# A perceiver block on eight cores: centred weights on the raw residual, the deviation applied to the sums by halves, and a scan that reads delta*u from PSUM

## The chip, the cores and the metric

The kernel runs on all 8 cores of one Trainium2 chip, each core with its own 4 of the 32 batch items and no exchange between cores. The metric is the device time in microseconds (us) of the slowest core, taken as the median over runs. The engines are TensorE (PE), VectorE (DVE), ScalarE (ACT), GpSimd (POOL) and SyncE (SP, which here only issues DMAs). Each has its own queue and they meet by semaphores.

## The reference, cut to what matters

All of it is float32. `_layernorm` is over the 256 channels, without gain or offset.

```python
x = x + xattn(_layernorm(x), ctx, ctx, Wq, bq, Wk, bk, Wv, bv, Wo, bo)   # 16 heads of 64, 32 queries, 257 keys
x = x + ssm(_layernorm(x), W_x, W_dt, b_dt, A_log, D, W_out, b_out)
x = x + ffn(_layernorm(x), k0, k1, k2, s0, s1, s2)                       # weights of +1 and -1, 256-1024-1024-256

def ssm(x, ...):                       # x: (32, 32, 256)
    A = -exp(A_log)                    # (256, 16)
    x_dbl = x @ W_x                    # 64 columns for delta, 16 for B, 16 for C
    delta = softplus(x_dbl[..., :64] @ W_dt + b_dt)
    dA = delta * A                     # per state n
    dA_cumsum = exp(sum of dA over the later steps)
    xs = cumsum(delta * x * B * dA_cumsum) / (dA_cumsum + 1e-12)
    y = sum over n of xs * C
    return (y + x * D) @ W_out + b_out
```

## The kernel before

A core holds 4 batch items of 32 steps, which is 128 rows: one partition per step. The program is one hand-written list of instructions per engine; nothing reorders it, and each waits by `wait_ge` on named semaphores. It has three stages.

**Attention** (to 57.7 us of the profile). Queries are multiplied with the key weights first, so scores are taken against the context itself. Eight units (`scores`, `turn_probs`, `weighted_context`) are pipelined by hand. At the end come `values(0)`, `weighted_context(6)`, two matmuls that fold the delta weights `W_x[:, :64] @ W_dt` into one `wc` (L544), the residual plus bias put into PSUM bank 2 by a matmul with the identity (L548), `weighted_context(7)`, `project(0)`, `values(1)` and `project(1)`, whose last sum is `attn_summed`.

**State space stage** (57.7 to 85.5 us). DVE takes the statistics of the rows, ACT the inverse deviation (`inverse_deviation`, L712), DVE the normalised rows `xn2`. PE is kept busy with matmuls on zeros (`keep_awake`, L401, counts in `WARM`), turns `xn2`, and multiplies `xn2T` with `wc` on top of the bias `bdt` (a one-row matmul, L558) and with the B and C columns. Softplus is DVE min, ACT Exp, ACT Ln, DVE max (L1038, L819, L821, L1042), each 256 wide; its result is `delta`. PE sums `delta` over the later steps as rows (L577) and as columns (L579); ACT copies the columns to `rT`.

The 16 states are worked in four chunks `c` of `NCH` = 4, each a tile of 128x1024. For a chunk, the exponents come from DVE (chunk 0, L1047), from PE by a matmul of `rT` with diagonal matrices (chunks 1 and 2, `decay_logs`) or from POOL (chunk 3, L369). ACT turns them into decays `w` (L829 to L838) and then, by Ln and Exp, into inverses `inv_w` (L845, L854); there are two buffers of inverses, so chunk `c` waits for the terms of chunk `c - 2` (L844). Decays times `du` = `delta * xn2` give `driven`: chunks 0 and 1 and half of 2 on DVE (L1056, L1058), the rest on POOL (L375, L377). PE multiplies `driven` with the masked B (`tri_b`, made on POOL, L355) in `numerators` (L608), into five half banks in turn (`NUM_BANK`). DVE multiplies with C and the inverse: `term` (L1065), 4 per chunk. Terms are added in pairs (DVE L1082 for chunk 0, POOL L382 for chunks 1 and 2, none for chunk 3) and PE turns them and adds them up by float32 matmuls with the identity (`turn_and_add`, L617), on top of the skip term, a matmul of the diagonal matrix of `D` with `xn2T` (L628).

**Hidden layers** (to 99.3 us). ACT copies the sum `yT`, PE multiplies it with the centred output weight onto the centred residual `x1c` (L650, L656), and the two ±1 layers follow. This stage is the same in both kernels.

## Time and profile before

| | before |
|---|---|
| median of 3 runs | 104.13 us (103.3 to 104.9) |
| the profiled execution | 103.39 us, its span 101.4 us on core 0 (99.3 to 101.4 over the cores) |
| outside the span | 1.99 us |
| busy, share of the span | PE 88%, PE weight loads 74%, DVE 64%, ACT 56%, POOL 40% |
| granted TensorE clock, mean of a core | 0.997 to 1.000 |
| DMA | 10.40 MB; hardly anything after 42 us but the output |

The span is from the first to the last instruction of the slowest core. The chain of waits is the row of work that ended last, followed back from the end; what is not on it may be moved or shortened at no effect until it gets onto it. A record of PE with float32 operands stands for half an instruction: one float32 matmul has two records, a transpose one. DVE, ACT and POOL records of the same engine overlap by their start-up, so the distance between starts is the price of one in a row.

### The profile page before, as it was taken

The page shows a single profiled execution, that of the slowest core. Times are in us where ns is not written, and L with a number is a line of the kernel's source. Part 1 is how long each engine was busy: PE and PEld are TensorE (multiplying, and loading weights), DVE is VectorE, ACT ScalarE, POOL GpSimd, SP SyncE. Part 2 cuts the span into 40 slices and gives each one's busy share as a digit, 9 for nine tenths or more (in the row PEclk, how much of TensorE's full clock was granted, in tenths as well). Part 3 has the DMA queues.
Part 4 walks back from the last instruction along what each step waited for, and adds up shares of the span by engine and source line. Part 5 has one row for each costly group of instructions (what it writes and reads, how often), then busy time and mean ns, then how long its engine had stood idle before and what let it go on. Part 6 is the DMA issues. An engine that isn't in the chain of part 4 may idle for free.

```text
span 101.4 us, 1811 instructions; the slowest of 8 cores (99.3 to 101.4 us)
## 1 busy us (share of the span) xinstructions
PE 89.4 (88%) x665; PEld 75.2 (74%) x665; DVE 64.9 (64%) x142; ACT 57.2 (56%) x132; POOL 40.5 (40%) x41
## 2 busy tenths in 40 slices
PE   5947899977999599999999999599598999999990
PEld 2226898867999499999797646346387797889980
DVE  1332293987977388978445874589999830586551
ACT  5200436795570999989995012399927802654530
POOL 3000770999993960000000371999991800000000
DMA  2699999999999891000000000000000000000001
GB/s 59 54 344 264 327 303 287 325 372 279 292 334 296 166 256 71 0 6 0 0 0 0 0 0 0 0 0 6 0 0 0 0 0 0 0 6 0 0 0 52
DMA packets 4025, 10.40 MB, mean 102 GB/s; under 512 B 561, under 2 KB 1330, under 8 KB 3506
## 3 DMA queue, kind: packets, MB, share of 16 engines
q1 hardware_dynamic: 4018, 10.30, 33.9%
q8 instruction: 5, 0.08, 0.3%
q14 instruction: 2, 0.02, 0.0%
HBM read 10.17 MB, written 0.13 MB: 102 GB/s over the span
## 4 chain that ended last, share of the span: by engine, by line
PE 65%; DVE 13%; ACT 8%; DMA 6%; issue 4%; SPq 0%; DVEq 0%
PE ps L397 22%; PE ps L677 7%; DMA wq<-in_wq 6%; PE ps L389 5%; PE ps L617 5%; PE ps L390 4%; PE ps L516 4%; PE ps L476 3%; PE ps L435 3%; PE ps L404 2%; DVE driven L1056 2%; PE ps L704 2%; DVE driven L1058 2%; PE ps L608 2%; DVE terms L1065 2%
## 5 line engine op out<-in xcount | busy, mean ns | idle before, releaser
L972 DVE SCALAR_TENSOR_TENSOR zT<-last_probs,rows,ps 128x256 f32<-128x256 f32 x16 | 7.0, 477 | 6.1 <-PE ps L397 6.1
L347 POOL TENSOR_SCALAR w<-w_raw,sign 128x2048 fp32r<-128x2048 f32 x1 | 2.0, 1970 | 20.4 <-DVE w_raw L990 20.4
L737 ACT ACTIVATE ps<-ps,neg_max 128x257 f32<-128x257 f32 x16 | 7.3, 456 | 3.4 <-DVE neg_max L946 3.4
L397 PE MATMUL ps<-pT_hi,ctx_hi 128*128 128x256 f32 x32 | 6.8, 293 | 2.7 <-DVE pT_lo L962 1.4
L404 PE MATMUL ps<-idle 128*128 128x512 bf16 x25 | 8.0, 465 | 1.2 <-DVE idle L896 1.2
L608 PE MATMUL ps<-driven,tri_b 128*128 128x256 f32 x32 | 7.5, 381 | 1.1 <-DVE driven L1056 1.1
L677 PE MATMUL ps<-h,w 128*128 128x256 f32 x64 | 8.2, 284 | 0.1
L729 ACT CAST qk_hi<-ps 128x512 fp32r<-128x512 f32 x8 | 4.2, 597 | 6.9 <-PE ps L435 6.9
L677 PEld LDWEIGHTS ps<-h,w 128*128 128x128 f32 x64 | 7.8, 188 | 0.5 <-DVE h L1101 0.3
L608 PEld LDWEIGHTS ps<-driven,tri_b 128*128 128x128 f32 x32 | 5.9, 190 | 2.7 <-issue 1.8
L758 ACT ACTIVATE w<-k,sign 128x1024 fp32r<-128x1024 uint8 x5 | 6.3, 1266 | 2.4 <-DMA k<-in_k 2.4
L962 DVE TENSOR_TENSOR pT_lo<-ps,pT_hi 128x256 fp32r<-128x256 f32 x16 | 6.0, 417 | 2.2 <-ACT pT_hi L747 2.1
L397 PEld LDWEIGHTS ps<-pT_hi,ctx_hi 128*128 128x128 f32 x32 | 5.0, 189 | 3.2 <-issue 3.1
L305 POOL CAST ctxT_hi<-ctxT_raw 128x516 fp32r<-128x516 f32 x4 | 2.5, 615 | 12.0 <-DMA ctxT_raw<-in_ctxT 12.0
L397 PE MATMUL ps<-ctxT_hi,qk_hi 128*128 128x258 f32 x32 | 7.2, 306 | 0.0
L1065 DVE SCALAR_TENSOR_TENSOR terms<-ps,bc,inv 128x256 f32<-128x256 f32 x16 | 6.5, 470 | 0.4 <-ACT inv L854 0.4
L397 PE MATMUL ps<-ctxT_lo,qk_hi 128*128 128x258 f32 x32 | 6.4, 283 | 0.0
L397 PE MATMUL ps<-ctxT_hi,qk_lo 128*128 128x258 f32 x32 | 6.4, 283 | 0.0
L397 PE MATMUL ps<-pT_hi,ctx_lo 128*128 128x256 f32 x32 | 6.4, 280 | 0.0
L397 PE MATMUL ps<-pT_lo,ctx_hi 128*128 128x256 f32 x32 | 6.3, 279 | 0.0
L747 ACT CAST pT_hi<-ps 128x256 fp32r<-128x256 f32 x16 | 5.2, 375 | 2.0 <-PE ps L476 2.0
L939 DVE TENSOR_TENSOR qk_lo<-ps,qk_hi 128x512 fp32r<-128x512 f32 x8 | 5.0, 682 | 1.9 <-ACT qk_hi L729 1.9
(156 smaller groups left out, 244.8 us busy)
## 6 DMA issues: line engine op xcount, KB each, us to landing
ctxT_raw<-in_ctxT SPq DMA_DIRECT2D x4, 258.0 KB, 10.0
wq<-in_wq SPq DMA_DIRECT2D x2, 512.0 KB, 7.3
wkT<-in_wk SPq DMA_DIRECT2D x2, 512.0 KB, 8.4
ctx_raw<-in_ctx SPq DMA_DIRECT2D x4, 256.0 KB, 10.7
wv<-in_wv SPq DMA_DIRECT2D x1, 1024.0 KB, 14.8
wo<-in_wo SPq DMA_DIRECT2D x1, 1024.0 KB, 16.8
k<-in_k SPq DMA_DIRECT2D x1, 1024.0 KB, 18.7
a_rows<-in_a_rows SPq DMA_DIRECT2D x1, 1024.0 KB, 13.9
```

Source lines behind the costliest of these rows:

```text
L389: pe.matmul(dst, lhs(0), rhs(0), start=start, stop=False)
L397: last = pe.matmul(dst, lhs[i](k), rhs[j](k), start=(n == 0), stop=(n == 5))
L404: pe.matmul(bank(b), idle[:, 0:P], idle[:], start=True, stop=True)
L608: last = pe.matmul(bank(NUM_BANK[half % len(NUM_BANK)], D, j * D), tri_b[:, c * NCH + n, :], driven[c][:, :, n, :], start=True, stop=True)
L617: last = pe.matmul(bank(c, P), part[:, c * P:(c + 1) * P], ident, start=False, stop=end)
L677: return pe.matmul(bank(H2_BANK[i], 2 * P, j * 2 * P), w1[:, c, f:f + P], parts(h1, c), start=first, stop=(c == FC - 1), skip_group_check= ...
L737: last = act.activation(exps, exps, ACT.Exp, bias=neg_max[:, u % PB, gi:gi + 1], accum_out=row_sum[:, u % PB, gi:gi + 1])
L747: act.copy(pT_hi[u % 2][:, k].rearrange("p g n -> p (g n)"), turned_place(u, k)) \
L758: act.activation(w1[:, c, :], k1[:, c, :], ACT.Identity, scale=sign1[:, 0:1], bias=sign1[:, 1:2]) \
L962: dve.tensor_tensor(pT_lo[u % 2][:, k].rearrange("p g n -> p (g n)"), turned_place(u, k), pT_hi[u % 2][:, k].rearrange("p g n -> p (g n)") ...
L972: last = dve.scalar_tensor_tensor(zT[:, c, half * H // 2:(half + 1) * H // 2, b * L:(b + 1) * L], last_probs[u % 2][:].rearrange("p (h q) ...
L1065: dve.scalar_tensor_tensor(terms[c][:, n, :].rearrange("p (c d) -> p c d", c=DC), bank(NUM_BANK[(2 * c + n // 2) % len(NUM_BANK)], D, (n % ...
```

## The change

The sums are regrouped, the result stays the same function.

- **The raw residual is turned.** The residual is added by DVE from `xb` in SBUF (`x1`), not by PE in PSUM. PE turns `x1` itself. The weight `W_x` (delta, B and C columns together, `wxT`) is centred over the channels on ACT, so the product with the raw rows equals that with the centred rows; the deviation `rstd` is applied to the sums, which are per row. `wc` is now made after `project(1)` in two halves, `wx_bc` is turned by PE between `project(0)` and `values(1)`. `xn2` and the skip row `xn2 * D` go to POOL.
- **By halves.** The sums for delta are two of 128 columns in banks 6 and 4. DVE applies `rstd` and bias (`bdt` is now a broadcast tile), and min, Exp, Ln and max run 128 wide, twice. `keep_awake` is left with 3 matmuls on zeros here.
- **The scan.** `du` is written by DVE into PSUM bank 5, and all four `driven` are on DVE, with `du` read from there. Exponents of chunks 2 and 3 come from POOL (`decay_logs` is left with chunk 1), which no longer makes `driven` nor adds terms. There are four buffers of inverses, so `logs` waits for no terms. All 16 terms are turned one by one by PE in transpose mode and added in one bank (`turn_terms`), with the skip row turned first. `x1b` and `x1c` are made later.
- **Small.** Three tiny DVE instructions on the scales move to the start of the program. `a_rows` grows from 1.0 to 1.5 MB, and `bdt` and `dskip` are broadcast loads of 128 KB on SP's queue ahead of `bout`.

```diff
-WARM = [9, 3, 9, 2, 2]
+WARM = [9, 3, 3]
...
-        NUM_BANK = [4, 5, 6, 2, 3]
+        NUM_BANK = [4, 6, 1, 2, 3]
+        DU, Y = 5, 0
+        DT_BANK, R_BANK = [6, 4], [1, 0]
...
-            pool.tensor_tensor(x1b[:], x1[:], bout[:], ALU.add).then_inc(sig["x1b_ready"], 1)
...
+            pool.wait_ge(sig["x1_ready"], 1)
+            pool.wait_ge(sig["var2_ready"], 1)
+            pool.wait_ge(sig["rstd2_ready"], 1)
+            pool.tensor_scalar(xn2[:], x1[:], mv[:, 1, 0:1], rstd[:, 1:2], ALU.subtract, ALU.mult).then_inc(sig["xn2_ready"], 1)
...
+            pool.wait_ge(sig["xn2_ready"], 1)
+            pool.tensor_tensor(skip[:], xn2[:], dskip[:], ALU.mult).then_inc(sig["skip_ready"], 1)
...
             pool.wait_ge(sig["bc_ready"], 1)
             masked_b(0)
+            masked_b(1)
...
+            pool.wait_ge(sig["rows_ready"], DC)
+            for c in range(2, CH):
+                pool.tensor_tensor(w[c][:], a_rows[:, c - 1], spread(r_rows[:].rearrange("p (c d) -> p c d", c=DC), 2, NCH),
+                                   ALU.mult).then_inc(sig["last_logs"], 1)
+            for c in range(2, CH):
                 masked_b(c)
...
-            pool.tensor_tensor(w[CH - 1][:], a_rows[:, 1], spread(r_rows[:].rearrange("p (c d) -> p c d", c=DC), 2, NCH),
-                               ALU.mult).then_inc(sig["last_logs"], 1)
...
-            pool.wait_ge(sig["w_ready"], 4)
-            pool.tensor_tensor(driven[2][:, 0], w[2][:, 0], du_wide[:, 0], ALU.mult).then_inc(sig["driven_pool"], 1)
-            pool.wait_ge(sig["w_ready"], 5)
-            pool.tensor_tensor(driven[3][:], w[3][:], du_wide, ALU.mult).then_inc(sig["driven_pool"], 1)
...
-                pool.tensor_tensor(parts_of_y[c][:], terms[c][:, 0:2], terms[c][:, 2:4], ALU.add) \
...
+            pool.wait_ge(sig["bout_in"], 16)
+            pool.tensor_tensor(x1b[:], x1[:], bout[:], ALU.add).then_inc(sig["x1b_ready"], 1)
...
-                last = pe.matmul(bank(3, D, c * D), wxdT[:, c * P:(c + 1) * P], wdt[:], start=True, stop=True)
...
-            pe.matmul(bank(2, D), ident, xb[:], start=True, stop=False)
             weighted_context(UNITS - 1)
...
             project(0)
+            pe.wait_ge(sig["wx_c_ready"], 1)
+            for c in range(DC):
+                last = pe.matmul(bank(5, 2 * NS, c * 2 * NS), wxT_c[:, c * P:(c + 1) * P],
+                                 ident_sb[0:RANK + 2 * NS, RANK:RANK + 2 * NS], start=True, stop=True)
+            last.then_inc(sig["wx_turned"], 1)
             values(1)
             project(1)
...
-            pe.matmul(bank(6, D), ones[:], bdt[:], start=True, stop=False)
-            keep_awake(WARM[2], 1)
-            pe.wait_ge(sig["xn2_ready"], 1)
+            def delta_weight(c):
+                pe.matmul(bank((3, 1)[c], D), wxT_c[0:RANK, c * P:(c + 1) * P], wdt[:], start=True, stop=True) \
+                    .then_inc(sig["wc_summed"], 1)
+            pe.wait_ge(sig["wdt_in"], 16)
+            delta_weight(0)
+            pe.wait_ge(sig["x1_ready"], 1)
             for c in range(DC):
-                last = pe.transpose(bank(0, P, c * P), xn2[:, c * P:(c + 1) * P], ident)
-            keep_awake(WARM[3], 1)
-            two(bank(6, D), lambda k: xn2T[:, k, :], lambda k: wc[:, k, :], start=False).then_inc(sig["dt_summed"], 1)
...
-            pe.matmul(bank(7, D), ident, x1b[:], start=True, stop=False)
-            keep_awake(WARM[4], 1)
+                last = pe.transpose(bank(0, P, c * P), x1[:, c * P:(c + 1) * P], ident)
+            last.then_inc(sig["x1_turned"], 1)
+            delta_weight(1)
+            pe.wait_ge(sig["rx1T_ready"], 1)
+            for k in range(DC):
+                pe.wait_ge(sig[("wc_first", "wc_second")[k]], 1)
+                for i in range(DC):
+                    last = pe.matmul(bank(DT_BANK[i], P), rx1T[:, k, :], wc[:, k, i * P:(i + 1) * P], start=(k == 0), stop=(k == 1))
+                    if k:
+                        last.then_inc(sig["dt_summed"], 1)
+            pe.wait_ge(sig["wx_ready"], 1)
+            two(bank(5, 2 * NS), lambda k: rx1T[:, k, :], lambda k: wx_bc[:, k, :]).then_inc(sig["bc_summed"], 1)
+            keep_awake(WARM[2], 7)
...
-            pe.wait_ge(sig["delta_ready"], 1)
-            pe.matmul(bank(1, D), tri_after, delta[:], start=True, stop=True).then_inc(sig["rows_summed"], 1)
+            for i in range(DC):
+                pe.wait_ge(sig["delta_ready"], i + 1)
+                pe.matmul(bank(R_BANK[i], P), tri_after, delta[:, i * P:(i + 1) * P], start=True, stop=True) \
+                    .then_inc(sig["rows_summed"], 1)
             for c in range(DC):
-                last = pe.matmul(bank(4, P, c * P), delta[:, c * P:(c + 1) * P], tri_after, start=True, stop=True)
+                last = pe.matmul(bank(3, P, c * P), delta[:, c * P:(c + 1) * P], tri_after, start=True, stop=True)
             last.then_inc(sig["r_summed"], 1)
...
-            def turn_and_add(part, end=False):
-                for c in range(DC):
-                    last = pe.matmul(bank(c, P), part[:, c * P:(c + 1) * P], ident, start=False, stop=end)
+            def turn_rows(rows, first=False, end=False):
+                for k in range(DC):
+                    last = pe.matmul(bank(Y, P, k * P), rows[:, k * P:(k + 1) * P], ident, is_transpose=True,
+                                     start=(first and k == 0), stop=end, skip_group_check=True)
                 return last
...
+            def turn_terms(c):
+                for n in range(NCH):
+                    if n < NCH - 1:
+                        pe.wait_ge(sig["term_ready"], (NCH - 1) * c + n + 1)
+                    else:
+                        pe.wait_ge(sig["terms_ready"], c + 1)
+                    last = turn_rows(terms[c][:, n, :], end=(c == CH - 1 and n == NCH - 1))
+                return last
...
             numerators(0)
             numerators(1)
+            pe.wait_ge(sig["skip_ready"], 1)
+            turn_rows(skip[:], True)
+            turn_terms(0)
             numerators(2)
...
-                pe.matmul(bank(c, P), diag_d[:, c, :], xn2T[:, c, :], start=True, stop=False)
...
-                turn_and_add(parts_of_y[0][:, i, :])
+            turn_terms(1)
             numerators(3)
...
-                last = turn_and_add(terms[CH - 1][:, n, :], end=(n == NCH - 1))
+            turn_terms(2)
+            pe.wait_ge(sig["x1b_ready"], 1)
+            pe.matmul(bank(7, D), ident, x1b[:], start=True, stop=False)
+            last = turn_terms(CH - 1)
...
+            act.activation(wxT_c[:], wxT[:], ACT.Copy, scale=-1.0 / D, accum_out=wx_mean[:]).then_inc(sig["wx_mean_ready"], 1)
...
+            act.activation(wxT_c[:], wxT[:], ACT.Identity, bias=wx_mean[:]).then_inc(sig["wx_c_ready"], 1)
...
+            act.wait_ge(sig["wx_turned"], 1)
+            act.copy(wx_bc[:].rearrange("p c n -> p (c n)"), bank(5, DC * 2 * NS)).then_inc(sig["wx_ready"], 1)
+            act.wait_ge(sig["wc_summed"], 1)
+            act.copy(wc[:, 0], bank(3, D)).then_inc(sig["wc_first"], 1)
+            act.wait_ge(sig["x1_turned"], 1)
+            act.copy(rx1T[:].rearrange("p c n -> p (c n)"), bank(0, D)).then_inc(sig["rx1T_ready"], 1)
             inverse_deviation(1)
...
+            for i in range(DC):
+                some = sp[:, i * P:(i + 1) * P]
+                act.wait_ge(sig["sp_min"], i + 1)
+                act.activation(some, some, ACT.Exp).then_inc(sig["sp_exp"], 1)
+                act.wait_ge(sig["sp_exp"], i + 1)
+                act.activation(some, some, ACT.Ln, bias=1.0).then_inc(sig["sp_ln"], 1)
...
-            layernorm(1, bank(2, D), "attn_summed", xn2[:], keep=x1[:])
...
-            dve.scalar_tensor_tensor(x1c[:], x1[:], mv[:, 1, 0:1], bout_c[:], ALU.subtract, ALU.add) \
-                .then_inc(sig["x1c_ready"], 1)
-            dve.tensor_copy(xn2T[:].rearrange("p c n -> p (c n)"), bank(0, D)).then_inc(sig["xn2T_ready"], 1)
...
-            dve.tensor_scalar(sp[:], bank(6, D), SP_CAP, None, ALU.min).then_inc(sig["sp_min"], 1)
+            dve.wait_ge(sig["attn_summed"], 1)
...
+            dve.tensor_tensor(x1[:], bank(2, D), xb[:], ALU.add).then_inc(sig["x1_ready"], 1)
+            dve.wait_ge(sig["x1_ready"], 1)
+            statistics(1, x1[:])
+            dve.wait_ge(sig["wc_summed"], DC)
+            dve.tensor_copy(wc[:, 1], bank(1, D)).then_inc(sig["wc_second"], 1)
...
+            dve.wait_ge(sig["rstd2_ready"], 1)
+            for i in range(DC):
+                v = bank(DT_BANK[i], P)
+                dve.wait_ge(sig["dt_summed"], i + 1)
+                dve.scalar_tensor_tensor(v, v, rstd[:, 1:2], bdt[:, i * P:(i + 1) * P], ALU.mult, ALU.add) \
+                    .then_inc(sig["v_ready"], 1)
+                dve.wait_ge(sig["v_ready"], i + 1)
+                dve.tensor_scalar(sp[:, i * P:(i + 1) * P], v, SP_CAP, None, ALU.min).then_inc(sig["sp_min"], 1)
             dve.wait_ge(sig["bc_summed"], 1)
-            dve.tensor_copy(bc[:], bank(5, 2 * NS)).then_inc(sig["bc_ready"], 1)
-            dve.tensor_tensor(delta[:], bank(6, D), sp[:], ALU.max).then_inc(sig["delta_ready"], 1)
+            dve.tensor_scalar(bc[:], bank(5, 2 * NS), rstd[:, 1:2], None, ALU.mult).then_inc(sig["bc_ready"], 1)
+            for i in range(DC):
+                some = slice(i * P, (i + 1) * P)
+                dve.wait_ge(sig["sp_ln"], i + 1)
+                dve.tensor_tensor(delta[:, some], bank(DT_BANK[i], P), sp[:, some], ALU.max).then_inc(sig["delta_ready"], 1)
...
-            dve.wait_ge(sig["rows_summed"], 1)
             for c in range(DC):
-                dve.tensor_tensor(w[0][:, c], a_rows[:, 0, c], spread(bank(1, P, c * P), 1, NCH), ALU.mult) \
+                dve.wait_ge(sig["rows_summed"], c + 1)
+                dve.tensor_tensor(w[0][:, c], a_rows[:, 0, c], spread(bank(R_BANK[c], P), 1, NCH), ALU.mult) \
                     .then_inc(sig["first_logs"], 1)
...
+            dve.wait_ge(sig["xn2_ready"], 1)
+            dve.wait_ge(sig["delta_ready"], DC)
...
+            dve.tensor_tensor(bank(DU, D), delta[:], xn2[:], ALU.mult).then_inc(sig["du_ready"], 1)
+            for c in range(DC):
+                dve.tensor_copy(r_rows[:, c * P:(c + 1) * P], bank(R_BANK[c], P)).then_inc(sig["rows_ready"], 1)
...
-            for c in range(2):
+            def driven_by(c):
                 dve.wait_ge(sig["w_ready"], c + 2)
-                dve.tensor_tensor(driven[c][:], w[c][:], du_wide, ALU.mult).then_inc(sig["driven_dve"], 1)
-            dve.wait_ge(sig["w_ready"], 4)
-            dve.tensor_tensor(driven[2][:, 1], w[2][:, 1], du_wide[:, 1], ALU.mult).then_inc(sig["driven_dve"], 1)
+                dve.tensor_tensor(driven[c][:], w[c][:], spread(bank(DU, D).rearrange("p (c d) -> p c d", c=DC), 2, NCH),
+                                  ALU.mult).then_inc(sig["driven"], 1)
...
-                    bc[:, col:col + 1], inv_w[c % 2][:, :, n, :], ALU.mult, ALU.mult) \
+                    bc[:, col:col + 1], inv_w[c][:, :, n, :], ALU.mult, ALU.mult) \
...
+            driven_by(0)
...
+            dve.scalar_tensor_tensor(x1c[:], x1[:], mv[:, 1, 0:1], bout_c[:], ALU.subtract, ALU.add) \
+                .then_inc(sig["x1c_ready"], 1)
+            driven_by(1)
             for c in range(CH):
+                if c == 1:
+                    driven_by(2)
+                    driven_by(3)
...
-                    dve.tensor_tensor(parts_of_y[0][:], terms[0][:, 0:2], terms[0][:, 2:4], ALU.add) \```

How the instructions moved. First PE around the turned rows, from the last four matmuls of `project(1)` to the sums over `delta` (`ps` is PSUM, `xn` is `xn2`, `x` is `x1`). Before:

```order
L516 MATMUL ps<-wo,oT 128x256 x4
L558 MATMUL ps<-bdt,ones 128x256
L404 MATMUL ps<-idle 128x512 x9
L562 MATMUL ps<-ident,xn_74 128x128 x2
L404 MATMUL ps<-idle 128x512 x2
L389 MATMUL ps<-wc,xn2T 128x256
L390 MATMUL ps<-wc,xn2T 128x256
```

and of the change:

```order
L508 MATMUL ps<-wo,oT 128x256 x4
L547 MATMUL ps<-wdt,wxT_c 128x256
L554 MATMUL ps<-ident,x_72 128x128 x2
L547 MATMUL ps<-wdt,wxT_c 128x256
L561 MATMUL ps<-wc,rx1T 128x128 x4
L381 MATMUL ps<-wx_bc,rx1T 128x32
L382 MATMUL ps<-wx_bc,rx1T 128x32
L396 MATMUL ps<-idle 128x512 x3
```

The nine matmuls on zeros between the last projection and the transposes are gone; the two halves of `wc` stand around the transposes in their place.

Then DVE in the scan, from the exponents of chunk 0 on (the numbers behind `driven`, `decay` and `terms` are those of buffers, in rising order of chunks). Before:

```order
L1047 TENSOR_TENSOR decay_81<-a_rows,ps 128x512 x2
L1049 COPY r_rows<-ps 128x256
L1056 TENSOR_TENSOR driven_87<-decay_81,du 128x1024
L1056 TENSOR_TENSOR driven_88<-decay_82,du 128x1024
L1058 TENSOR_TENSOR driven_89<-decay_85,du 128x512
L1065 SCALAR_TENSOR_TENSOR terms_91<-ps,bc,inv_83 128x256 x4
L1082 TENSOR_TENSOR part_95<-terms_91 128x512
L1065 SCALAR_TENSOR_TENSOR terms_92<-ps,bc,inv_84 128x256 x4
```

and of the change:

```order
L1053 TENSOR_TENSOR decay_80<-a_rows,ps 128x512 x2
L1058 TENSOR_TENSOR ps<-delta,xn_74 128x256
L1060 COPY r_rows<-ps 128x128 x2
L1066 TENSOR_TENSOR driven_86<-decay_80,ps 128x1024
L1083 SCALAR_TENSOR_TENSOR x1c<-x_72,mv,bout_c 128x256
L1066 TENSOR_TENSOR driven_87<-decay_81,ps 128x1024
L1074 SCALAR_TENSOR_TENSOR terms_90<-ps,bc,inv_82 128x256 x4
L1066 TENSOR_TENSOR driven_88<-decay_84,ps 128x1024
L1066 TENSOR_TENSOR driven_89<-decay_85,ps 128x1024
L1074 SCALAR_TENSOR_TENSOR terms_91<-ps,bc,inv_83 128x256 x4
```

DVE has one and a half `driven` more, `du` and `x1c` besides, and no pair of terms to add; `driven` of chunks 2 and 3 stand behind the terms of chunk 0.

Last PE behind the numerators. Before:

```order
L608 MATMUL ps<-driven_89,tri_b 128x256 x4
L628 MATMUL ps<-xn2T,diag_d 128x128 x2
L617 MATMUL ps<-ident,part_95 128x128 x4
L608 MATMUL ps<-driven_90,tri_b 128x256 x4
L617 MATMUL ps<-ident,part_96 128x128 x4
L617 MATMUL ps<-ident,terms_94 128x128 x4
L617 MATMUL ps<-ident,part_97 128x128 x4
L617 MATMUL ps<-ident,terms_94 128x128 x4
```

and of the change:

```order
L606 MATMUL ps<-ident,terms_90 128x128 x8
L597 MATMUL ps<-driven_88,tri_b 128x256 x4
L606 MATMUL ps<-ident,terms_91 128x128 x8
L597 MATMUL ps<-driven_89,tri_b 128x256 x4
L606 MATMUL ps<-ident,terms_92 128x128 x8
L631 MATMUL ps<-x1b,ident 128x256
L606 MATMUL ps<-ident,terms_93 128x128 x8
```

`numerators(3)` now stands behind the turned terms of chunk 1, and behind it come two blocks of eight transposes and the matmul of `x1b`.

## Rows read from the trace of the kernel before

**Rows 1.** The chain of waits, attention's end: start us, us, what.
```profile
49.07 1.06 PE ps L544 x4
50.12 0.63 PE ps L548 x2
50.75 1.40 PE ps L397 x12
52.15 1.73 PE ps L516 x8
```

**Rows 2.** The same chain, from the first matmul after an idle stretch.
```profile
23.47 1.65 PE ps L397 x12
```

**Rows 3.** The timeline of DVE and ACT: start, us, instructions [idle before <-releaser].
```profile
49.11 0.87 DVE L972 SCALAR_TENSOR_TENSOR zT<-last_probs,rows,ps 128x256 f32<-128x256 f32 x2 [0.64 <-PE ps L397]
57.79 0.43 DVE L900 BATCH_NORM_STATS2 stats<-ps 128x6 f32<-128x256 f32 x1 [0.37 <-PE ps L516]
58.47 0.29 ACT L715 ACTIVATE lnv<-mv,eps 128x1 f32<-128x1 f32 x1 [3.77 <-DVE mv L902]
```

**Rows 4.** The chain of waits from the statistics to the sums over delta.
```profile
58.37 2.05 PE ps L404 x9
60.42 0.23 PE ps L562 x2
...
62.85 0.42 ACT sp L819
...
63.74 0.44 DVE delta L1042
...
64.98 0.46 PE ps L579 x4
...
65.84 1.21 ACT decay L831 x2
```

**Rows 5.** The groups by line and shape on DVE, 64 to 84 us: count, busy us, mean ns.
```profile
L1065 DVE SCALAR_TENSOR_TENSOR terms<-ps,bc,inv 128x256 f32<-128x256 f32 x16 | 6.5, 470 | 0.4 <-ACT inv L854 0.4
L1056 DVE TENSOR_TENSOR driven<-decay,du 128x1024 f32<-128x1024 f32 x2 | 5.1, 2551 | 0.5 <-ACT decay L831 0.4
L1047 DVE TENSOR_TENSOR decay<-a_rows,ps 128x512 f32<-128x512 f32 x2 | 1.3, 684 | 0.9 <-PE ps L577 0.9
```

**Rows 6.** The timeline of POOL and DVE in the scan.
```profile
64.93 3.04 POOL L355 TENSOR_TENSOR tri_b<-masks,bc 128x512 f32<-128x512 f32 x3
67.92 3.35 POOL L369 TENSOR_TENSOR decay<-a_rows,r_rows 128x1024 f32<-128x1024 f32 x1
...
69.16 3.20 DVE L1056 TENSOR_TENSOR driven<-decay,du 128x1024 f32<-128x1024 f32 x1
71.23 2.29 POOL L375 TENSOR_TENSOR driven<-decay,du 128x512 f32<-128x512 f32 x1
...
73.48 2.82 POOL L377 TENSOR_TENSOR driven<-decay,du 128x1024 f32<-128x1024 f32 x1
...
75.74 1.11 DVE L1082 TENSOR_TENSOR part<-terms 128x512 f32<-128x512 f32 x1
```

**Rows 7.** The timeline of ACT: first and last of seven instructions 128x1024 in a row.
```profile
67.07 1.15 ACT L845 ACTIVATE inv<-decay,eps 128x1024 f32<-128x1024 f32 x1
...
72.87 1.05 ACT L854 ACTIVATE inv<-inv 128x1024 f32<-128x1024 f32 x1
```

**Rows 8.** The chain of waits in the scan's second half.
```profile
74.07 1.58 DVE terms L1065 x4
...
78.06 1.73 PE ps L608 x8
...
79.83 4.01 PE ps L617 x32
```

**Rows 9.** The timeline of PE, matmuls on zeros at the start.
```profile
1.19 3.88 PE L404 MATMUL ps<-idle 128*128 128x512 bf16 x9 [1.19 <-DVE idle L896]
```

**Rows 10.** A stretch of the scan: busy us (instructions) per engine, granted clock, DMA.
```profile
70.00:73.00 3.00, 1.88 (x9) 1.36 (x8) 3.00 (x2) 3.00 (x5) 3.00 (x2) 1.00 0.02 5
```

180 lines of the change are left out of this document (58 added, 122 removed).

## The prediction

> **What bounds the kernel now.** I read the granted clock of all cores first (one level throughout, no core slower than the rest), then the chain of waits, since the change lies between 49 and 84 us, and there the chain changes engine some thirty times: no engine's busy share says what an edit is worth. The chain shows three things.
>
> In the attention's end PE is on the chain all the time, also with the two matmuls of `wc` and the one of the residual [rows 1]; but `weighted_context(7)` behind them also needs DVE's `zT` of unit 6, ready at 49.11 + 0.87 = 49.98 [rows 3].
>
> From 57.79 on, one thing is done at a time. Nine matmuls on zeros hold PE until 60.42, and only then come the transposes [rows 4]. From there to the sums over `delta` each hop carries a whole 256-wide tile; `delta` is ready at 63.74 + 0.44 = 64.18 and its columns are summed at 64.98 + 0.46 = 65.44 [rows 4].
>
> In the scan DVE is the pace. `driven` takes 2551 ns on average for 1024 columns, while the exponents, with one operand in PSUM, take 684 for 512 [rows 5]. The starts tell why: DVE's second `driven` begins at 69.16 and ends at 72.36, POOL's 128x1024 ends at 71.27, so 1.09 us of the 3.20 are work. POOL's next (71.23) ends at 73.52, 1.16 after DVE's; the pair sum at 75.74 ends 0.55 after POOL's `driven` ended at 76.30 [rows 6]. Two engines that each read two SBUF tensors take turns, whole instructions at a time, and DVE's terms, with one operand in PSUM, are not touched: they keep their 1.58 for four [rows 8] beside POOL's 2.82 [rows 6]. At the end PE is behind: a numerator chunk 1.73, then 4.01 for 16 float32 matmuls that turn and add, until 83.84 [rows 8].
>
> **The change part by part.**
>
> *Attention's end: nothing.* PE loses 1.06 + 0.63 [rows 1], but `weighted_context(7)` can't start before 49.98 plus a hop of 0.14 to PE and then takes 1.65, as after any idle stretch [rows 2]: 51.77 in place of 52.15. `project(0)` 1.73 [rows 1] ends at 53.50. The two small matmuls that turn `wxT` come next: between 0 and the 0.46 of two 128-wide ones [rows 4]; I take 0.4, and the end is 53.9 against 53.88. The extra ACT work before 58 us (centring `wxT`, half as much `a_rows` again, about 2 us in all) is covered by the 3.77 us that ACT waits ahead of the deviation [rows 3]; without that cover it would come in full. The larger loads end well before they are used, and the three tiny DVE instructions at the start lie in a wait for the first weights; both cost nothing.
>
> *Turned rows and halves: -2.4.* `x1` costs DVE what a 256-wide read of PSUM costs, 0.43 [rows 3]: 58.2. PE has meanwhile made half of `wc` (half of 1.06 [rows 1], to 58.3), turns `x1` in 0.23 [rows 4] to 58.6, makes the other half to 59.1. ACT copies `wc`'s first half and the turned rows (0.37 each, estimated from 0.40 between 65.44 and 65.84 [rows 4]) to 59.06, and has the deviation 0.5 later (two tiny instructions, the first 0.29 [rows 3]), at 59.56; DVE copies the second half to 59.55. PE's four 128-wide matmuls cost half of 0.46 each: the two delta sums stand at 59.9 and 60.15. The 128-wide steps of DVE and ACT are not in the trace: between half of 0.44 and of 0.42 [rows 4], if columns were all, and the whole of it, if start-up were all. I take 0.29 and 0.33, nearer to half, since 256 columns at 0.44 and 512 at 0.64 in a row leave some 0.2 of start-up. Four DVE steps end at 61.1, ACT's four, which overlap them, at 61.9, the second half of `delta` at 62.2 (before: 64.18). PE's rows and columns, 3 x 0.23 with a hop, end at 63.05 against 65.44. Bounds: six steps in a row at 0.07 less or 0.13 more give -2.8 and -1.6.
>
> *Scan, ACT.* `rT` to 63.44, two halves 1.21 [rows 4], then eleven instructions of 1024 columns, as the inverses wait for no terms any more. Seven such take 73.92 - 67.07 = 6.85, 0.98 each [rows 7]: 64.65 + 10.8 + 0.5 for three waits of Exp on its own Ln = 75.95. The wait for terms that this removes would be followed by POOL's exponents if they were late. They are not: the 3.35 [rows 6] holds a wait for DVE's first `driven`, which ends at about 69.1, where the second begins, and the work is the 2.2 from there to 71.27; begun at 64.45, they end at 66.7 and, behind `x1c`, at 69.3, and ACT wants them at 67.7 and 69.7.
>
> *Scan, DVE: the bound.* From 62.2: exponents 1.28 (two of 0.64 in a row), `du` 0.42 once POOL's `tri_b` (1.02 each [rows 6]) is through, two copies: 64.45. `driven` from PSUM is in no row; bounds are 1.09, the net SBUF time, and 1.37, twice 684 [rows 5]. I take 1.2, as start-up comes once. `driven(0)` from 64.67 to 65.9; `x1c` reads two SBUF tensors and waits for POOL until 66.7, to 67.1; `driven(1)` 68.3; terms 0 (1.58) 69.9; `driven(2)`, `(3)` 72.3; terms 1, 2 and 3 at 73.9, 75.5, 77.1. Two `driven` and a pair sum cost DVE 5.1 [rows 5] + 1.11 [rows 6] before, four `driven` cost it 4.8 now.
>
> *Where `du` lies.* One row-based comparison bears on the choice: four `driven` from PSUM cost 4 x 0.1 more than net SBUF ones, but the two before cost 2.9 us more than net for POOL's turns. The Trainium skill, "VectorE: DVE Perf Modes", section "Rules for kernel authors", says that a matmul output may be used in place, but should be copied to SBUF first if many operations follow. Extended to `du`, which four instructions read, it would keep the tile in SBUF, and by it the sum would be 0.4 us lower on DVE without POOL beside it; the row of 3.20 us says that with POOL beside it it would be higher.
>
> *Scan, PE's end.* `numerators(3)` is queued behind the turned terms of chunk 1: 73.9 + 0.14 + 0.23 = 74.27, and 1.73 [rows 8] gives 76.0. Eight transposes at 0.115 (two in 0.23 [rows 4]) are 0.92; `x1b`, one 256-wide matmul of 0.43 (four in 1.73), then the last eight: 76.92, 77.35, 78.27. Terms 3 are there by 77.1, so PE ends the scan, at 78.27 against 83.84: **-5.57**. The hidden layers start from there and are unchanged. 2.4 of it come from the middle, 3.2 from the scan.
>
> The sum against the profiled execution: 103.39 - 5.57 = 97.8. The median of the three runs lies 0.7% above that execution, so I put the new median at 98.5.
>
> **The rivals.** What a measurement of this kernel tells from no change is about 2%, here 102.05 to 106.2.
>
> *The middle gains nothing.* Two half-wide chains with their waits cost as much as one wide one, and the deviation arrives after the sums. Against: nine matmuls on zeros (2.05) go whatever the halves do. Price: 2.0, time 100.5. Chance 0.13.
>
> *POOL's second exponents get ahead of `x1c`.* In rows 6 the waiting engine had its turn each time. If POOL's next instruction wins, `x1c` waits 2.2 longer and all of DVE behind it: 100.7. Chance 0.10.
>
> *A turned term costs as much as a matmul.* Adding in transpose mode is not in the trace; priced as an added float32 matmul (4.01 for 16, 0.25), two blocks of eight and part of a third are exposed, some 2.3 us: 100.8. Chance 0.06. Two of these three together: 102.5, chance 0.05.
>
> *Slower: the clock falls.* PE has two levels: nine matmuls of 512 columns take 3.88 us at the start [rows 9], 0.43 each or 1.2 GHz, and 2.05 at 58.37 [rows 4], 0.23 or 2.4 GHz; the granted clock reads 1.00 [rows 10]. Before, PE stays at the upper level through a stretch with 1.88 us of work in 3 [rows 10], the 16 records after it coming every 0.23 us. The change takes away ten matmuls on zeros and fills the scan with 34 transposes between waits. PE's work from `delta` on is about 0.9 + 1.8 + 6.9 + 3.9 + 0.4 = 14 us in a plan of 16; at the lower level it is 28, and the scan ends at 90, time 110. If the clock falls only with the first turned terms (69.9), 7.8 us of work become 15.6 and the scan ends at 85.5: 106. It decides if it falls before about 71. Against: matmuls take up most of the scan on the new plan, more than in the stretch of rows 10. Chance 0.05 in all, at 107. The Trainium skill, "TensorE: Matmul & The Clock Gate", Part 4: PE-mode transpose, holds that the warm state does not engage for transpose-mode work, which doesn't count as busy in the same way. It speaks for this case; no row here has a long run of transposes alone.
>
> *The change doesn't gain at all*, since something waits that I see in no row: 0.02, within 2%.
>
> **How the numbers follow.** The forecast has 0.59: its own range is 97.2 to 99.8, from the bounds of the halves (-0.4, +0.8), of `driven` (-0.3, +0.5) and the spread of the medians (0.7%). The range to the rivals of 100.5 to 100.8 leaves out only the pair and the clock, and something at the lower end: 96.9 to 101.3. Faster by over 2%: the forecast, the three single rivals and a small part of the pair, 0.90; within 2%: 0.05; slower 0.05.
>
> **What the new profile would show.** `project(1)` still ends near 57.7. The second half of `delta` is ready near 62.2, the columns summed near 63.1. `driven` has a mean of 1.1 to 1.4 us and does not wait for POOL; POOL's two exponents take 2.2 us each; one `x1c` shows a wait of a microsecond. ACT has no wait for terms. Transposes come every 0.115 us, also when they add. The last turned term is at 78 to 79, and the hidden layers take the same 17.6 us to the span's end. I am wrong on the middle if `delta` is later than 63, on the turns if `driven` stays near 2 us, on PE if a 256-wide record is over 0.4 us apart from the next.

## The result, and the profile after it

The changed kernel takes 98.43 us, the median of 4 runs (97.65 to 98.83), against 104.12 of the kernel before in the same session (4 runs, 103.3 to 104.9). The ratio is 0.947, with a 95% interval of 0.943 to 0.951: faster by 5.3%. The forecast was 98.5, the range 96.9 to 101.3. In some executions, of most kernels here, the cores of one die or of both are granted a lower clock and the time is longer; the ratios leave these out.

The head of the page of the kernel after, with the busy time of each engine:

```profile
span 96.9 us, 1775 instructions; the slowest of 8 cores (94.3 to 96.9 us)
PE 83.7 (86%) x647; PEld 72.0 (74%) x647; DVE 63.0 (65%) x147; ACT 59.1 (61%) x139; POOL 33.1 (34%) x36
```

Whole times of this kernel scatter by about 1%, because attention ends at another moment on each core and in each execution (profiled executions, before: 55.7 to 57.8 us, median 56.8; after: 56.2 to 58.7, median 57.1). What follows that moment agrees from core to core within 0.02 us, up to `yT`. So I cut each profiled execution into stages, all counted from the start of the DVE instruction that reads attention's sum (before: 57.79 [rows 3]; after, core 1: 58.69):

| stage, us | before | after | change | forecast |
|---|---|---|---|---|
| to the end of `delta`'s last step | 6.37 | 5.01 | -1.36 | -1.98 |
| from there to ACT's copy `rT` | 1.31 | 1.02 | -0.29 | -0.4 |
| scan: from there to ACT's copy `yT` | 18.41 | 14.87 | -3.54 | -3.2 |
| attention's sum to `yT` | 26.09 | 20.91 | -5.18 | -5.57 |
| `yT` to the span's end | 17.49 to 17.58 | 17.26 to 17.32 | -0.25 | 0 |

The middle gave less than forecast, the scan more. This is the middle in the kernel after, the chain of waits of core 1 (start us, us, engine and line; the `x` counts records, and L508 is the end of `project(1)`), which answers to [rows 4]:

```profile
57.79 0.86 PE ps L508 x4
58.65 0.63 PE ps L547 x2
59.28 0.37 PE ps L554 x2
59.65 0.62 PE ps L547 x2
60.27 1.02 PE ps L561 x6
...
61.41 0.37 DVE ps L1039
...
63.25 0.46 PE ps L571 x2
...
63.75 0.49 PE ps L571 x2
64.24 0.46 PE ps L574 x4
...
64.72 0.37 ACT rT L852
```

Here L547 makes the halves of `wc`, L554 turns `x1`, L561 sums towards `delta`. The profile's timeline of DVE on that core, for the copy of `wc`'s second half and both halves of `delta` (start us, us, engine, line, operation, what ended the idle time before it):

```profile
60.31 0.42 DVE L1033 COPY wc<-ps 128x256 f32<-128x256 f32 x1 [0.52 <-PE ps L547]
61.41 0.36 DVE L1039 SCALAR_TENSOR_TENSOR ps<-ps,rstd,bdt 128x128 f32<-128x128 f32 x1 [0.68 <-PE ps L561]
...
62.81 0.29 DVE L1048 TENSOR_TENSOR delta<-ps,sp 128x128 f32<-128x128 f32 x1
63.41 0.29 DVE L1048 TENSOR_TENSOR delta<-ps,sp 128x128 f32<-128x128 f32 x1 [0.30 <-ACT sp L818]
```

DVE reads the first sum 0.68 us after its copy has ended (60.73 to 61.41). That wait is about half of the middle's shortfall at `delta`; the other half lies before the copy, as the point-by-point part shows.

The scan, by line (durations in ns, min/median/max), which answers to [rows 5, 6], and POOL's exponents in the timeline:

```profile
L1066 DVE TENSOR_TENSOR driven<-decay,ps x4: 1205/1207/1220, 66.3 to 72.4; 128x1024 f32<-128x1024 f32 x4
L1083 DVE SCALAR_TENSOR_TENSOR x1c<-x,mv,bout_c x1: 1210/1210/1210, 67.4 to 67.4; 128x256 f32<-128x256 f32 x1
65.98 4.87 POOL L370 TENSOR_TENSOR decay<-a_rows,r_rows 128x1024 f32<-128x1024 f32 x2 [0.95 <-DVE r_rows L1060]
```

All four `driven` take 1.2 us, the first two beside POOL's exponents and the last two beside its `tri_b` (70.82 to 72.85); before, they took 2.55 on average. Only `x1c`, which reads two SBUF tensors, still waits for POOL. After that PE is the pace of the scan, in the chain from 69.91 on:

```profile
69.91 1.96 PE ps L597 x8
71.87 1.09 PE ps L606 x10
72.96 1.73 PE ps L597 x8
74.69 0.96 PE ps L606 x8
75.65 1.73 PE ps L597 x8
77.38 0.87 PE ps L606 x8
78.25 0.43 PE ps L631 x2
78.69 0.87 PE ps L606 x8
```

From the numerators of chunk 1 (L597) to the last turned term (L606) each piece starts where the one before it ends.

### The profile page after: what moved, and what is told of

The parts are those of the page before. It is cut to its first block, busy times and chain, and to the rows that moved or that the text cites. A ratio compares the mean times of both kernels' runs of the same rounds, so it can differ in the third digit from the quotient of the medians.

```text
span 96.9 us, 1775 instructions; the slowest of 8 cores (94.3 to 96.9 us)
## 1 busy us (share of the span) xinstructions
PE 83.7 (86%) x647; PEld 72.0 (74%) x647; DVE 63.0 (65%) x147; ACT 59.1 (61%) x139; POOL 33.1 (34%) x36
## 4 chain that ended last, share of the span: by engine, by line
PE 58%; DMA 12%; DVE 11%; ACT 7%; SPq 5%; issue 4%; DVEq 0%
PE ps L389 20%; DMA ctx_raw<-in_ctx 12%; PE ps L664 7%; PE ps L597 6%; SPq L279 5%; PE ps L606 4%; PE ps L508 4%; PE ps L468 3%; PE ps L381 3%; DVE driven L1066 2%; ACT ps L724 2%; PE ps L691 2%; PE ps L382 2%; PE ps L471 2%; PE ps L547 1%
## 5 line engine op out<-in xcount | busy, mean ns | idle before, releaser
L975 DVE SCALAR_TENSOR_TENSOR zT<-last_probs,rows,ps 128x256 f32<-128x256 f32 x16 | 7.0, 477 | 5.2 <-PE ps L389 5.2
L389 PE MATMUL ps<-pT_hi,ctx_hi 128*128 128x256 f32 x32 | 6.7, 289 | 4.0 <-issue 1.5
L597 PE MATMUL ps<-driven,tri_b 128*128 128x256 f32 x32 | 7.7, 384 | 0.7 <-DVE driven L1066 0.7
L389 PEld LDWEIGHTS ps<-pT_hi,ctx_hi 128*128 128x128 f32 x32 | 4.9, 188 | 4.5 <-issue 4.5
L389 PE MATMUL ps<-ctxT_hi,qk_hi 128*128 128x258 f32 x32 | 7.2, 305 | 0.6 <-POOL ctxT_lo L301 0.6
L597 PEld LDWEIGHTS ps<-driven,tri_b 128*128 128x128 f32 x32 | 5.8, 190 | 2.5 <-issue 1.9
L1074 DVE SCALAR_TENSOR_TENSOR terms<-ps,bc,inv 128x256 f32<-128x256 f32 x16 | 6.6, 473 | 0.1
L396 PE MATMUL ps<-idle 128*128 128x512 bf16 x15 | 5.6, 530 | 1.2 <-DVE idle L892 1.2
L389 PE MATMUL ps<-ctxT_lo,qk_hi 128*128 128x258 f32 x32 | 6.5, 283 | 0.0
L389 PE MATMUL ps<-ctxT_hi,qk_lo 128*128 128x258 f32 x32 | 6.4, 282 | 0.0
L389 PE MATMUL ps<-pT_hi,ctx_lo 128*128 128x256 f32 x32 | 6.3, 279 | 0.0
L389 PE MATMUL ps<-pT_lo,ctx_hi 128*128 128x256 f32 x32 | 6.3, 279 | 0.0
## 6 DMA issues: line engine op xcount, KB each, us to landing
ctxT_raw<-in_ctxT SPq DMA_DIRECT2D x4, 258.0 KB, 10.4
```

The costliest lines, as they stand in the source:

```text
L389: last = pe.matmul(dst, lhs[i](k), rhs[j](k), start=(n == 0), stop=(n == 5))
L396: pe.matmul(bank(b), idle[:, 0:P], idle[:], start=True, stop=True)
L597: last = pe.matmul(bank(NUM_BANK[half % len(NUM_BANK)], D, j * D), tri_b[:, c * NCH + n, :], driven[c][:, :, n, :], start=True, stop=True)
L975: last = dve.scalar_tensor_tensor(zT[:, c, half * H // 2:(half + 1) * H // 2, b * L:(b + 1) * L], last_probs[u % 2][:].rearrange("p (h q) ...
L1074: dve.scalar_tensor_tensor(terms[c][:, n, :].rearrange("p (c d) -> p c d", c=DC), bank(NUM_BANK[(2 * c + n // 2) % len(NUM_BANK)], D, (n % ...
```

## The experiments

The ratios are against the kernel before, on the same chip; the stages are read as above. Kernels whose names begin with "before" are edits of the kernel before, the others of the one after.

| kernel | to `delta` | to `rT` | scan | sum to `yT` | ratio (95%) |
|---|---|---|---|---|---|
| before | 6.37 | 7.68 | 18.41 | 26.09 | 1 |
| after | 5.01 | 6.03 | 14.87 | 20.91 | 0.947 (0.943 to 0.951) |
| e1 `du` in SBUF | 5.01 | 6.03 | 19.01 | 25.04 | 1.000 (0.996 to 1.004) |
| e2 whole width | 5.24 | 6.55 | 15.18 | 21.73 | 0.962 (0.957 to 0.967) |
| e3 turned by matmuls | 5.01 | 6.04 | 18.66 | 24.69 | 0.984 (0.976 to 0.991) |
| e4 two inverse buffers | 5.01 | 6.03 | 14.87 | 20.91 | 0.945 (0.940 to 0.950) |
| e5 `x1c` late | 5.01 | 6.03 | 14.67 | 20.71 | 0.948 (0.931 to 0.966) |
| e6 before, 3 zeros | 6.11 | 7.41 | 18.42 | 25.82 | 1.000 (0.993 to 1.007) |
| e7 before, `du` in PSUM | 6.38 | 7.68 | 17.75 | 25.43 | 1.002 (0.995 to 1.008) |
| e10 before, transposes | 6.38 | 7.68 | 17.18 | 24.86 | 0.990 (0.985 to 0.994) |
| e11 e7 and e10 together | 6.38 | 7.68 | 15.90 | 23.58 | 0.981 (0.971 to 0.991) |
| e12 less on PE | 5.01 | 6.04 | 14.41 | 20.45 | 0.940 (0.928 to 0.952) |

The stages are read on cores whose granted clock stayed at 1.00 in them; where it fell on others, the text says so.

### e1: `du` back in SBUF

```diff
-            dve.tensor_tensor(bank(DU, D), delta[:], xn2[:], ALU.mult).then_inc(sig["du_ready"], 1)
+            dve.tensor_tensor(du[:], delta[:], xn2[:], ALU.mult).then_inc(sig["du_ready"], 1)
```

(and `driven_by` reads `du` in place of the bank)

> The changed kernel with one thing undone: du lies in SBUF, so the four driven read two SBUF tensors; all else stays. Turns theory (DVE and POOL take turns, whole instructions at a time, when each reads two SBUF tensors): POOL's two exponents start at about the same time as the first driven, so driven 0 and 1 go from 1.2 us to 2 to 3 us each, POOL's exponents from 2.4 to 3.4 each, the stretch from DVE's read of the attention sum to ACT's copy of the turned sum goes from 20.9 to about 23.4, the time to about 100.9. Rival (a tile read four times is better kept in SBUF): driven at 1.1, time 98.0 to 98.4.

The scan became 4.14 us longer, which takes back 4.14 of the 5.18 that the change had brought, and the ratio is that of no change. The timeline of core 3, DVE and then POOL:

```profile
66.16 3.14 DVE L1066 TENSOR_TENSOR driven<-decay,du 128x1024 f32<-128x1024 f32 x1 [0.44 <-ACT decay L828]
69.23 2.57 DVE L1083 SCALAR_TENSOR_TENSOR x1c<-x,mv,bout_c 128x256 f32<-128x256 f32 x1
71.72 2.06 DVE L1066 TENSOR_TENSOR driven<-decay,du 128x1024 f32<-128x1024 f32 x1
...
75.27 1.21 DVE L1066 TENSOR_TENSOR driven<-decay,du 128x1024 f32<-128x1024 f32 x1
65.87 5.64 POOL L370 TENSOR_TENSOR decay<-a_rows,r_rows 128x1024 f32<-128x1024 f32 x2 [0.95 <-DVE r_rows L1060]
71.47 3.20 POOL L350 TENSOR_TENSOR tri_b<-masks,bc 128x512 f32<-128x512 f32 x2
```

DVE and POOL take turns by whole instructions again: `driven` 3.14, `x1c` 2.57, `driven` 2.06. The `driven` at 75.27, begun when POOL is done with `tri_b` (74.67) and nearly done with its last small instruction (75.37), takes 1.21, the same as one from PSUM, so PSUM itself costs DVE nothing here. The theory of turns holds; its price was too small (about 23.4 was expected from attention's sum to `yT`, 25.04 came), as I had not counted that `x1c` gets in line too and that PE stands idle behind DVE. While PE stands idle there the granted clock fell for a time in six of the eight cores. It isn't the cause: cores 1 and 7, at 1.00 throughout, took 19.0 like the others; only in cores 0 and 6 did it lengthen the scan as well, to 20.5 and 20.6.

### e2: the middle at full width

```diff
-                for i in range(DC):
-                    last = pe.matmul(bank(DT_BANK[i], P), rx1T[:, k, :], wc[:, k, i * P:(i + 1) * P], start=(k == 0), stop=(k == 1))
-                    if k:
-                        last.then_inc(sig["dt_summed"], 1)
+                last = pe.matmul(bank(6, D), rx1T[:, k, :], wc[:, k, :], start=(k == 0), stop=(k == 1))
+            last.then_inc(sig["dt_summed"], 1)
```

(and DVE's and ACT's steps on `v`, `sp` and `delta` in one piece of 256 columns)

> The changed kernel with the delta sums, the deviation, min, Exp, Ln and max 256 wide again, once each; the raw rows are still turned and the deviation is still applied to the sums. Theory of the prediction (halves overlap, six steps shorter by 0.13 to 0.15): delta comes 0.8 to 0.9 us later than now, time 99.3. Rival (a 128-wide step costs 0.3 to 0.4, and two of each stand on DVE, so halves overlap hardly more than they add): delta comes within 0.2 us of now, time 98.3 to 98.6, and the middle's gain is from the turned raw rows and the zeros left out.

At the end of `delta` the halves are worth 0.23 us, at `rT` 0.52 and at `yT` 0.82. A step of 256 columns is 0.50 and 0.44 on DVE and 0.43 on ACT, against 0.37, 0.29 and 0.31 for a half, so a half costs two thirds to three quarters of the whole, and two chains with their hand-overs leave little. What the halves buy is that PE's rows for the first half are made beside DVE's second: DVE's exponents begin 0.12 us behind `delta` in the kernel after (63.70 to 63.82), and 0.71 behind it here. So at `delta` the prediction's theory of the halves (0.8 to 0.9) was wrong and the rival (within 0.2) nearly right; 0.82 is reached only at `yT`, after 0.29 more by `rT` and 0.30 in the scan, and the latter was not taken apart. The rest of the middle's 1.65, which is 1.13, belongs to the raw rows and the missing zeros together. In cores 1 and 3 the granted clock fell for a time and the scan took 16.2.

### e3: the terms turned by matmuls

```diff
-                    last = pe.matmul(bank(Y, P, k * P), rows[:, k * P:(k + 1) * P], ident, is_transpose=True,
+                    last = pe.matmul(bank(Y, P, k * P), rows[:, k * P:(k + 1) * P], ident,
```

> The changed kernel with the 34 turned tiles as float32 matmuls with the identity in place of transposes. Theory (PE works without a gap from numerators(1) to the end of the scan, so all of it is exposed): 34 x 0.11 us, +3.7, time 102.1. Rival (DVE's terms are the bound, PE has slack until numerators(3)): only the last two blocks of eight count, +1.7, time 100.2.

PE in the timeline of core 1:

```profile
71.83 1.89 PE L597 MATMUL ps<-driven,tri_b 128*128 128x256 f32 x8
73.55 1.95 PE L606 MATMUL ps<-ident,terms 128*128 128x128 f32 x16
75.34 1.89 PE L597 MATMUL ps<-driven,tri_b 128*128 128x256 f32 x8
```

A block of eight turned terms is 16 records here and 1.79 us to the next numerators (73.55 to 75.34), against 8 records and 0.87 in the chain of the kernel after. The scan is 3.79 us longer: 34 turns at 0.11 more each, all exposed, since PE has no gap for them. A transpose that adds in PSUM costs half of the float32 matmul here, and e8 shows that one that doesn't add costs the same.

### e4: two buffers for the inverses

```diff
-        inv_w = [inv_w0, inv_w1, inv_w2, inv_w3]
+        inv_w = [inv_w0, inv_w1, inv_w0, inv_w1]
```

(and ACT waits for the terms of chunk c - 2 ahead of the logs of chunk c)

> The changed kernel with two buffers of inverses again, so that Ln of chunk 2 waits for the terms of chunk 0 and Ln of chunk 3 for those of chunk 1. Theory (on the new order both are done when ACT gets there: terms 0 at 71.3 against Ln at 73.0, terms 1 at 75.1 against 75.1): 0 to +0.2 us. Rival (the wait for terms was what the four buffers remove, 2.4 us on ACT in the kernel before): +1 to +2 us, time 99.5 to 100.5.

No stage moves by more than 0.01 us. In the new order the two added buffers, and the wait that they could remove, are worth nothing.

### e5: `x1c` behind POOL's work

```diff
-            dve.scalar_tensor_tensor(x1c[:], x1[:], mv[:, 1, 0:1], bout_c[:], ALU.subtract, ALU.add) \
...
+                if c == CH - 1:
+                    dve.wait_ge(sig["bout_c_ready"], 1)
+                    dve.scalar_tensor_tensor(x1c[:], x1[:], mv[:, 1, 0:1], bout_c[:], ALU.subtract, ALU.add) \
```

> The changed kernel with x1c moved on DVE from between driven 0 and 1 to ahead of the last chunk's terms, when POOL is idle. Theory (x1c reads two SBUF tensors, waits 0.8 us for POOL's exponents and holds driven 1, numerators(1) and then the gapless PE behind it): x1c takes 0.5 instead of 1.2, POOL's second exponents begin earlier, the scan ends 0.8 to 1.1 us earlier, time 97.4. Rival (ACT's decays of chunk 1 or PE further on are the bound): 0 to -0.3.

Ahead of the last chunk's terms, where it now stands, `x1c` takes 0.47 in place of 1.13 on the chain. The scan is only 0.20 us shorter. The timeline of PE:

```profile
64.23 3.98 PE L597 MATMUL ps<-driven,tri_b 128*128 128x256 f32 x16 [0.45 <-DVE driven L1066]
```

The numerators of chunks 0 and 1 now run on without a gap; the gap that they close was the 0.30 that PE had waited for the second `driven`. DVE won more, but PE, which hardly pauses from here to the end, can't pass it on. The theory (0.8 to 1.1 less) was wrong, the rival right.

### e6: the kernel before with three matmuls on zeros

```diff
-WARM = [9, 3, 9, 2, 2]
+WARM = [9, 3, 3, 2, 2]
```

> The kernel before with 3 in place of 9 matmuls on zeros between the last projection and the transposes. Theory (the nine end at 60.42 while the normalised rows are ready at 59.6): the transposes come 0.65 us earlier and all behind them, time 103.5. Rival 1 (the nine are hidden anyway): no change. Rival 2 (PE falls to its lower level without them): the 256-wide records behind it stand 0.4 us apart or more, time over 105.

The middle is 0.27 us shorter, less than half of what I expected. The transposes do start 0.57 us earlier, counted from attention's sum (1.90 after it, before 2.47). The chain of this kernel (core 0) shows where half of that is lost:

```profile
60.06 0.50 DVE xn L914
60.57 0.86 DVE x1c L1026
61.43 0.34 DVE xn2T L1029
...
61.91 0.67 PE ps L389 x2
```

DVE, which has to copy the turned rows (`xn2T`), is busy with `x1c` until 61.43. So the zeros hid a chain of nearly their own length: the statistics, the deviation, the normalised rows and `x1c`. Taking the zeros away alone leaves it bare; the change turns the raw rows and moves `x1c` behind the first `driven`. How much the zeros cost with `x1c` moved but the normalised rows kept was not run.

### e7, e10 and e11: the scan's two edits in the old kernel

Here `du` in PSUM and all `driven` on DVE (e7), the transposes (e10) and both (e11) were put into the kernel before, with its order, pair sums and buffers left as they are.

```diff
-            pool.tensor_tensor(driven[2][:, 0], w[2][:, 0], du_wide[:, 0], ALU.mult).then_inc(sig["driven_pool"], 1)
...
+            dve.tensor_tensor(bank(7, D, D), delta[:], xn2[:], ALU.mult).then_inc(sig["du_ready"], 1)
...
+                if c == 1:
+                    driven_by(2)
+                    driven_by(3)
```

```diff
-                    last = pe.matmul(bank(c, P), part[:, c * P:(c + 1) * P], ident, start=False, stop=end)
+                    last = pe.matmul(bank(c, P), part[:, c * P:(c + 1) * P], ident, is_transpose=True, start=False,
+                                     stop=end, skip_group_check=True)
```

> The kernel before with one part of the change alone: du written by DVE into a free half bank of PSUM and all four driven on DVE, reading it there; POOL makes no driven. Turned rows, zeros, halves, pair sums, matmul turns and two inverse buffers stay as before. Turns theory: driven 1.2 us each, no wait for POOL, DVE's terms end 2.5 to 3 us earlier, time 101.1 to 101.6. Rival (the scan's gain comes from the terms turned by transposes and the four buffers, and PE or ACT take over here): 0 to -1, time 103.1 to 104.1.

> The kernel before with one part alone: its 20 turned tiles (pair sums and the last chunk's terms) by transposes in place of float32 matmuls; du in SBUF, driven shared with POOL, all as before. Theory (PE works without a gap only for the last 7 us of the scan, and behind it DVE's terms, which end at 82.0 of the profile, are next): the scan ends 1.4 us earlier at most, from 18.4 us after rT to 17.0. Rival (PE's tail is the bound alone): 20 x 0.11 = 2.2 us less, 16.2.

> The kernel before with both parts: du in PSUM with all driven on DVE, and the turned tiles by transposes. With du alone the stretch from rT to the turned sum took 17.75 us, with PE gapless behind numerators(2). Theory (du frees DVE, transposes free PE, and neither helps much without the other): 17.75 less 2.0 to 2.2 = 15.6, so together more than the sum of the single gains of 0.66 and at most 1.4. Rival (they add up): 18.41 - 0.66 - 1.4 = 16.3 or more.

The scan gains 0.66, 1.23 and, together, 2.51, more than the sum of 1.89: each alone runs into the other's limit. So e7 went the rival's way, as PE takes over, while e10 (17.0 expected, 17.18) and e11 (15.6 expected, 15.90) came near their theories. With the float32 turns left in (e7, core 0) PE has no gap from 72.50 on, however early the terms are:

```profile
72.50 1.96 PE L596 MATMUL ps<-driven,tri_b 128*128 128x256 f32 x8 [1.29 <-DVE driven L1048]
...
74.75 1.06 PE L605 MATMUL ps<-ident,part 128*128 128x128 f32 x8
75.64 1.89 PE L596 MATMUL ps<-driven,tri_b 128*128 128x256 f32 x8
```

With the transposes and POOL's turns (e10, core 0) PE waits for POOL and DVE instead:

```profile
79.31 0.66 PE L617 MATMUL ps<-ident,part 128*128 128x128 f32 x4 [0.54 <-POOL part L382]
80.38 0.83 PE L617 MATMUL ps<-ident,terms 128*128 128x128 f32 x4 [0.41 <-DVE terms L1066]
```

The `terms` that PE waits for at 80.38 had themselves waited for ACT's inverse of chunk 3, and that one, with two buffers, for the terms of chunk 1: in the old order with transposes the two buffers stand in the chain.

From e11's 15.90 to the 14.87 of the kernel after, 1.03 us come from the rest of the change: chunk 2's exponents on POOL, no pair sums, four buffers of inverses, the skip term as a turned row, another order of `x1c` and `x1b`. No run takes these apart. In the chain of e11 (core 0) stand the first two, where PE's exponents for two chunks take 3.86 (1.96 for one in the kernel after) ahead of the first numerators:

```profile
65.14 3.86 PE ps L578 x8
...
71.77 0.42 DVE part L1078
```

ACT waits 1.19 us for terms in e11 too (76.39), but not in the chain.

### e8: sixty transposes alone

```diff
+            for _ in range(60):
+                pe.transpose(bank(6, P), ident, ident)
```

These sixty stand behind the last turned term, where only ACT's copy `yT` runs beside the first of them, to see whether a long stretch of transposes alone costs PE its clock.

> The changed kernel with 60 transposes of the identity (7 us at 0.115 each) put on PE between the scan's last turned term and the hidden layers; they are not part of the computation and write to a bank that nothing reads before it is overwritten. If transposes keep TensorE at its upper level: 60 x 0.107 to 0.115 = 6.4 to 6.9 us more, the eight records behind them 0.14 us apart as now (1.14 us for eight), the hidden layers as long as now, time 105. If they do not count as work for the level (the case that the prediction priced): the transposes or the records behind them come at half the rate, the eight take over 2 us, the hidden layers are longer by several us, time 109 or more.

The time of its single run was 105.92. The timeline of PE on core 4, and one stretch of 3 us within them (from:to, its length, busy us of PE, weight load, DVE, ACT, POOL, granted clock, DMA share, GB/s):

```profile
79.99 6.71 PE L635 MATMUL ps<-ident 128*128 128x128 f32 x60
...
86.98 1.06 PE L645 MATMUL ps<-yT,wout_c 128*128 128x128 f32 x8
```

```profile
82.00:85.00 3.00, 3.00 (x30) 3.00 (x28) 0.00 (x0) 0.00 (x0) 0.00 (x0) 1.00 0.02 5
```

The granted clock stays at 1.00, the 2.4 GHz level, and the matmuls behind take 1.06 for eight as in the kernel after (1.13). In PE's chain the sixty take 6.55, 0.109 us each; the part from `yT` to the end grows by some 6.2, to 23.5 to 23.8, as ACT's copy hides the first few. On all eight cores the granted clock reads 1.00 from 79 to 85 us: it doesn't fall in this stretch of transposes alone.

### e9: no matmuls on zeros in the middle

```diff
-            keep_awake(WARM[2], 7)
```

> The changed kernel without its last three matmuls on zeros. Theory (they end 0.7 us before delta is there, and PE's work around them is enough to keep its level): no change, within 0.1 us, records of 256 columns still 0.22 to 0.23 us apart. Rival (they keep the level up): the sums over delta and the numerators run at half the rate, the scan is longer by 3 us or more.

Leaving them out isn't free. In seven of eight cores the granted clock fell to 0.50, the 1.2 GHz level, in the middle, and the stage from attention's sum to `yT` took 22.0 to 23.2 us; in core 4 it took 20.90. No ratio was drawn from its five runs (99.50, 100.16 and three of 107.8 to 108.5 us). Three stretches of core 7, and the middle one of core 4:

```profile
60.00:63.00 3.00, 1.57 (x13) 1.30 (x12) 2.36 (x8) 1.18 (x4) 2.64 (x4) 0.98 0.00 0
63.00:66.00 3.00, 2.45 (x6) 1.38 (x6) 2.15 (x6) 2.10 (x4) 2.05 (x2) 0.50 0.00 0
66.00:69.00 3.00, 3.00 (x6) 1.56 (x5) 1.36 (x2) 1.30 (x2) 3.00 (x2) 0.50 0.02 5
```

```profile
63.00:66.00 3.00, 2.28 (x6) 1.00 (x7) 2.56 (x6) 2.97 (x5) 2.05 (x2) 1.00 0.00 0
```

And what it does to the matmuls on the rows of `rT`, in core 7 here and in core 1 of the kernel after:

```profile
64.39 3.75 PE L579 MATMUL ps<-diag,rT 128*128 128x512 f32 x4 [0.55 <-ACT rT L851]
```

```profile
65.24 1.96 PE L580 MATMUL ps<-diag,rT 128*128 128x512 f32 x4 [0.56 <-ACT rT L852]
```

The three matmuls on zeros that the change has kept buy 1.1 to 2.3 us in seven cores. The theory that they could go was wrong; the rival had the mechanism right and the size (3 us or more) too large. PE did the same work in all eight cores: in the 3 us that begin 2.57 after attention's sum, as the first stretch of core 7 does, it was busy 1.57 to 1.62 in every one of them, core 4 with 1.58, and 2.17 to 2.22 in the kernel after. Why core 4 kept its level was not found.

### e12: less work on PE at the end of the scan

Since PE sets the end, this takes work from it: the skip rows are turned in a gap ahead of the first numerators, `x1b` (0.43 on PE) is added by DVE behind the output's sum, and `x1c` is late as in e5, two chunks in.

```diff
+            pe.wait_ge(sig["rows_ready"], DC)
             pe.wait_ge(sig["skip_ready"], 1)
             turn_rows(skip[:], True)
+            numerators(0)
+            numerators(1)
...
-            pe.wait_ge(sig["x1b_ready"], 1)
-            pe.matmul(bank(7, D), ident, x1b[:], start=True, stop=False)
```

> The changed kernel with PE relieved in the scan: the skip row is turned right behind the exponents, where PE waits 0.45 us for driven 0; the residual x1b is added by DVE when it copies the output sums, in place of PE's matmul with the identity (0.43 us); x1c stands ahead of the terms of chunk 2, where DVE waited 0.3 us. All 34 tiles are still turned, and the result is the same. Theory (PE is gapless from numerators(0) on, so what leaves it shortens the scan until DVE's last term is the bound): from 14.87 us after rT to 14.2 to 14.4, time 97.8. Rival (DVE's or ACT's end is already the bound): 14.6 as with x1c moved alone.

From attention's sum to `yT` it takes 20.45, 0.46 less than the kernel after, in every core; of that the scan has 14.41, the upper end of what was expected. The part behind `yT` took 17.32 to 17.59 here, a little longer than the 17.26 to 17.32 of the kernel after, and the interval of the ratio overlaps that of the kernel after, so the whole time doesn't tell the two apart; the stage does.

## Why the prediction was right, and where its steps were off

*Attention's end, nothing: held.* PE of the kernel after waits ahead of `weighted_context(7)` for exactly the named tile, in the waits of PE on core 1:

```profile
PE ps L389 <- DVE zT L975: 1.1, 1, 1.1
```

Of the 1.69 us taken off PE that gives back 1.1, and the two turned `wxT_c` 0.46 (54.25 to 54.71); the other 0.2 is far below the scatter of attention's end.

*Turned rows and halves, -2.4: this step was mis-sized; it is -1.65.* The deviation is where it was forecast (ready 1.79 us after attention's sum is read, forecast 1.77). The chain from the first sum to the end of `delta` is as forecast in total, 61.41 to 63.70 = 2.29 against 2.3, though a step of DVE on `v` took 0.36 in place of 0.29. All of the missing 0.6 lies before it, in two parts. `wc`'s halves took 0.63 and 0.62, not 0.53 each, and the two transposes 0.37, not 0.23, so the copy of the second half ends 2.04 us after the start, forecast 1.76. That is 0.28. The first sum behind it was priced at 0.14 + 0.23, and DVE began to read it after 0.68: 0.31 more. The same error appears behind `delta`: the last row matmul was priced at 0.14 + 0.23 too, and it ends 0.54 after `delta` (63.70 to 64.24), 0.49 of it its own. The 0.23 is what a 128-wide float32 matmul adds in a row of them [rows 4]; the first after a wait took 0.46 and 0.49 in the chain above. The prediction took the rate of a row for single instructions behind waits. Its bounds (-2.8 and -1.6) just held the result. The rival that the middle gains nothing falls, but e6 gives it a part: of the 2.05 us of matmuls on zeros only 0.27 was to be had by leaving out six of the nine and nothing else. Its other half, that two half-wide chains gain nothing over a whole one, is nearly true at `delta`: 0.23 (e2).

*Scan, ACT: held.* The last inverse ends 12.7 us after `rT` (77.43 - 64.72), forecast 12.9, and ACT waits for no terms.

*Scan, DVE: its times held, its place as the bound did not.* `driven` from PSUM took 1.207 (forecast 1.2), and `x1c` waits for POOL once: it holds 1.13 on the chain and 0.47 when alone (e5). POOL's exponents took 2.36 and 2.55, not 2.2. POOL's second ones did not get ahead of `x1c`: after each POOL instruction the waiting DVE instruction ran. e1 shows the mechanism, and shows it larger than I had it. But the prediction let DVE set the pace up to the terms of chunk 1, and PE only behind them. In the trace DVE sets it only up to the second `driven` (69.76); from 69.91 on it is PE. What DVE wins in e5 is worth 0.20 at the end; with work taken off PE as well (e12) it is 0.46.

*Where `du` lies.* With `du` in SBUF the scan is 4.14 us longer (e1). The Trainium skill, "VectorE: DVE Perf Modes", section "Rules for kernel authors", says that a matmul output is either used in place or copied to SBUF first when many operations follow. The second choice, extended to `du`, is what e1 measured, and it loses here. The Trainium skill, "SBUF — State Buffer", section "SBUF: two separate sides", says that a DVE instruction with two SBUF inputs and a GpSimd one that reads SBUF lock each other out, each for its whole instruction. The traces agree: `driven` takes 3.14 and 2.06 beside POOL in e1, and 1.21 in the kernel after.

*Scan, PE's end: 0.3 better than forecast.* From `rT` to `yT` the scan took 14.87 against 15.2. The forecast had PE waiting for the terms of chunk 1 at 73.9, but they ended 10.4 us after `rT` (75.16 - 64.72), not 10.8, and PE's pieces follow each other without a gap from 69.91 on. Turned blocks took 0.87 to 0.96 (forecast 0.92), `x1b` 0.43 as forecast. That a turned term might cost as much as a matmul is excluded (e3).

*The end, no change: off by 0.25.* From `yT` to the span's end it took 17.26 to 17.32, before 17.49 to 17.58. The difference lies in the second hidden layer, on PE: from the first to the last of its 64 records it took 7.80 (core 1), before 8.06 (core 0), and the median record took 276 ns against 281, at a granted clock of 1.00 in both. The code of this layer is the same. Two cores of one execution of e12 show both values (7.79 in core 0, 8.02 in core 5), so the edit isn't all of it; what sets it was not found.

*The clock.* It didn't fall in the profiled execution of the kernel after, whose mean granted clock is 0.996 or more on every core. The slower rival gave two reasons, fewer matmuls on zeros and many transposes. Transposes keep the level (e8); what loses it is the thin stretch around `delta`, when the last three matmuls on zeros go too (e9). The Trainium skill, "TensorE: Matmul & The Clock Gate", Part 4: PE-mode transpose, says that transposes don't count as busy in the same way. By it, e8 could have ended at the lower level; the measured 0.109 us each and the granted clock of 1.00 decide against that here.

The sum: -5.18 to `yT`, -0.25 behind it, +0.90 because attention ended later on the slowest core (58.69 against 57.79): 103.39 - 4.53 = 98.86, and the profiled execution shows 98.83. The 98.5 was close partly by luck: the middle's shortfall of 0.75 and the gains of 0.34 and 0.25 behind it nearly offset each other.

## What to carry to other kernels

When two engines that both read pairs of SBUF tensors slow each other, move the operand that is read most often into PSUM: four reads of one tile were worth 4.14 us here. Price a small matmul behind a wait by a row in which it stood behind a wait, not by its rate in a row of them. Remove two limits of one loop together and measure both together, since alone they gave 0.66 and 1.23 and together 2.51; and keep the dummy matmuls of a thin stretch until a run without them has shown the clock on all cores.

## What the runs showed of the hardware

- A transpose of 128x128 float32 that adds in PSUM took 0.109 us in a row (0.87 for eight), the same as one that doesn't (6.55 for sixty, e8); an adding float32 matmul of the same shape took 0.22 (1.79 for eight).
- Sixty transposes in a row kept TensorE at 2.4 GHz. Without the three matmuls on zeros, seven of eight cores fell to 1.2 GHz in or behind a stretch in which PE was busy 1.57 to 1.62 of 3 us; the eighth, with 1.58 at the same place, stayed up. So a profile of one core can't show that such an edit is safe.
- DVE took 1.21 us for 128x1024 with one operand in PSUM, and 1.21 with both in SBUF and POOL idle (the second of the two from 75.27 on in e1); with both in SBUF beside a POOL instruction of 2.35 us, begun 0.29 us before it, it took 3.14.
- Beside POOL's `tri_b`, which took 1.03 each, `driven` from PSUM took 1.21: neither delayed the other.
